# Another order for the first half of a two-layer hybrid block: strands picked by an estimated clock per engine, and bias rows in three bf16 pieces

### What is the reference?

```python
q, k, v = x @ Wq + bq, x @ Wk + bk, x @ Wv + bv     # per head, 16 heads of 16
k = k / (norm(k) + 1e-6)
beta = sigmoid(x @ Wbeta + bbeta)
def _step(Sm, (q_t, k_t, v_t, beta_t)):
    delta = v_t - Sm @ k_t
    Sm = Sm + beta_t * outer(delta, k_t)
    return Sm, Sm @ q_t
x = x + delta_rule(layernorm(x)) @ Wo + bo
x = x + experts(layernorm(x))
x = x + attention(layernorm(x))
x = x + experts(layernorm(x))
```

### What was edited?

The generator `project` is split in five: `normalise`, `project`, `scale`, `relate` and `fetch`. The output rows, the first residual rows and the shared expert get generators of their own (`rows`, `lift`, `shares`). The credits are gone: `put` keeps an estimated clock per engine from a table of estimated durations, a strand is available when the time at which its last stage ended is not past TensorE's clock, and `turn_of` takes the first available strand of a list in order of priority, with the expert tiles let in at least every 2.7 us. The output product of a step is put ahead of the copy of the new state. The bias rows, 1 x 784 and 1 x 256 in float32, are split once into three bf16 rows, and added with a product over three rows of ones in bf16; the copy of the values is scaled in place. The second half of the list is put as before.

```diff
+HOP, SLACK, EVERY = 0.25, 0.6, 2.7
+LOADS = 3.2
+TAKES = {
+    "ln_stat": [("DVE", 1.1)], "ln_rstd": [("POOL", 1.7)], "ln_norm": [("ACT", 1.2)], "ln_turn": [("PE", 0.5)],
...
+    "k_sum": [("DVE", 0.45)], "k_pow": [("POOL", 7.2)], "k_scale": [("DVE", 0.9)],
...
+}
...
     def put(*stage):
         order.append(stage)
+        if stage[0].startswith("t_"):
+            moment[0] = free["PE"]
+        for engine, us in TAKES.get(stage[0], ()):
+            begin = moment[0] if engine == "DMA" else max(free[engine], moment[0])
+            moment[0] = free[engine] = begin + us
+        moment[0] += hop[0]
+
+    def ready(*key):
+        return done.get(key, free["PE"] + 1.0) <= free["PE"]
+
+    def turn_of(strands):
+        now = free["PE"]
+        live = [t for t in strands if not t.done]
+        able = [t for t in live if t.at <= now and (t is not solving or free["DVE"] <= now)]
+        t = able[0] if able else min(live, key=lambda t: t.at)
+        if streams[1] in able and now - paced[0] > EVERY:
+            t, paced[0] = streams[1], now
+        free["PE"] = max(now, t.at)
+        moment[0], n = t.at, len(order)
+        hop[0] = HOP if t is strands[0] else SLACK
+        t.step()
+        if len(order) == n:
+            t.at = free["PE"] + 0.2
+        elif t is streams[1]:
+            t.at = free["PE"]
+        else:
+            t.at = moment[0]
...
-    def project():
+    def normalise():
         for n in range(NT // 2):
+            while len(blocks) > 1:
+                yield LIGHT
...
+    def project():
+        for m in range(NT):
+            while not blocks or (m >= NR and m - NR not in chained) or m - 2 > max(split, default=m):
+                yield LIGHT
...
+    def scale():
+        for m in range(NT):
+            while not ready("square", m):
+                yield LIGHT
+            put("k_pow", m)
...
+    def relate():
+        for m in range(NT):
+            while not ready("split", m):
+                yield LIGHT
...
+    def fetch():
+        for n in range(NT // 2):
+            while not ready("sent", 2 * n + 1) or n - 2 > max(solved, default=n):
                 yield LIGHT
             put("d_fetch", n)
...
-    ahead, inverse, state = Strand(project()), Strand(solve()), Strand(chain())
-    while not state.done:
-        state.step()
-        streams[0].run(HEAD_RATE)
-        streams[1].run(TILE_RATE)
-        streams[2].run(SUM_RATE)
-        ahead.run(PROJECT_RATE)
-        inverse.run(INVERSE_RATE)
-        zeros.run(0.5)
-    while NB - 1 not in added:
-        advance()
+    both, solving = Strand(shares()), Strand(solve())
+    main = [Strand(chain()), Strand(rows()), Strand(relate()), Strand(scale()), Strand(project()), solving, Strand(fetch()), Strand(normalise()),
+            Strand(lift())]
+    rest = [streams[0], both, streams[2], streams[1], zeros]
+    while not all(t.done for t in main):
+        turn_of(main + rest)
+    while not both.done:
+        turn_of(rest)
     put("second_setup")
...
-                o = e.matmul(psum[:, mi, 0:w], ones[:, :], bA[0:1, cols], start=False, stop=True)
+                o = e.matmul(psum[:, mi, 0:w], onesb[0:3, :], pieces[0:3, cols], start=False, stop=True)
...
-                e.matmul(psum[:, mi, 256:512], ones[:, :], boA[0:1, :], start=False, stop=True).then_inc(s["ow"], 1)
+                e.matmul(psum[:, mi, 256:512], onesb[0:3, :], pieces[0:3, 784:1040], start=False,
+                         stop=True).then_inc(s["ow"], 1)
```

More of the change, by code:

```diff
@@ L1 @@
 import math
-from collections import Counter
+from collections import Counter, deque
 import numpy as np
@@ L44 @@
 LIGHT = 0.35
-HEAD_RATE, TILE_RATE, SUM_RATE, PROJECT_RATE, INVERSE_RATE = 1.4, 1.0, 0.7, 1.4, 1.1
+HOP, SLACK, EVERY = 0.25, 0.6, 2.7
+LOADS = 3.2
+TAKES = {
+    "ln_stat": [("DVE", 1.1)], "ln_rstd": [("POOL", 1.7)], "ln_norm": [("ACT", 1.2)], "ln_turn": [("PE", 0.5)],
+    "ln_out": [("ACT", 0.6)], "p_in": [("SP", 0.5), ("DMA", LOADS)],
+    "p_qk": [("PE", 2.1)], "p_qk_out": [("ACT", 1.0)], "p_v": [("PE", 1.2)], "p_v_out": [("ACT", 0.6)],
+    "k_sum": [("DVE", 0.45)], "k_pow": [("POOL", 7.2)], "k_scale": [("DVE", 0.9)],
+    "k_turn": [("DVE", 1.2)], "k_split": [("ACT", 1.0), ("POOL", 0.3)], "d_pairs": [("PE", 1.2)],
+    "d_keep": [("ACT", 0.4), ("DVE", 0.2)], "d_send": [("SP", 0.5), ("DMA", LOADS)],
+    "d_fetch": [("SP", 8.0), ("DMA", LOADS)], "d_row": [("DVE", 0.7)], "d_back": [("SP", 0.5), ("DMA", LOADS)],
+    "d_inverse": [("SP", 4.0), ("DMA", LOADS)],
+    "s_read": [("PE", 1.2)], "s_rest": [("DVE", 0.95)], "s_solve": [("PE", 1.1)], "s_took": [("ACT", 0.4)],
+    "s_add": [("PE", 1.2)], "s_new": [("DVE", 0.7)], "d_out": [("PE", 1.2)], "s_rows": [("DVE", 0.45)],
+    "o_in": [("SP", 0.5)], "o_turn": [("PE", 0.35)], "o_copy": [("ACT", 0.4)], "o_proj": [("PE", 1.1)],
+    "o_add": [("DVE", 0.45)], "g_log": [("PE", 1.9)], "g_score": [("ACT", 0.3), ("POOL", 1.0)], "g_top": [("DVE", 3.0)],
+    "g_rest": [("DVE", 1.5)], "g_pick": [("DVE", 3.0)], "g_up": [("PE", 1.8)], "g_act": [("ACT", 0.9)],
+    "g_gate": [("DVE", 0.9)], "g_down": [("PE", 1.0)], "g_res": [("DVE", 0.8)],
+    "r_count": [("PE", 2.2)], "r_tiles": [("DVE", 1.5)], "r_base": [("PE", 0.5)], "r_key": [("DVE", 1.5)],
+    "r_ends": [("DVE", 1.5)], "r_expert": [("PE", 0.5)], "r_place": [("DVE", 2.0)], "r_index": [("DVE", 1.0)],
+    "r_weight": [("DVE", 1.0)], "x_row": [("POOL", 0.7)], "x_move": [("POOL", 4.2)], "y_gather": [("POOL", 1.1)],
+    "zero": [("SP", 0.5), ("DMA", 9.0)], "y_in": [("SP", 0.5)], "y_sum": [("DVE", 0.5)], "y_store": [("SP", 0.5)],
+    "t_turn": [("PE", 0.25)], "t_up": [("PE", 0.95)], "t_down": [("PE", 0.5)], "t_in": [("SP", 0.5)],
+    "t_weight": [("SP", 0.6)], "t_out": [("SP", 0.5)], "t_turned": [("ACT", 0.4)], "t_gate": [("DVE", 0.6)],
+}
 SCATTER, SPACE = 1.3, 2
@@ L91, in __init__ @@
     def __init__(self, gen):
-        self.gen, self.done, self.result, self.credit = gen, False, None, 0.0
+        self.gen, self.done, self.result, self.credit, self.at = gen, False, None, 0.0, 0.0
     def step(self):
@@ L129, in stages, with mark @@
     order = []
+    free, moment, hop = Counter(), [0.0], [HOP]
     def put(*stage):
         order.append(stage)
+        if stage[0].startswith("t_"):
[4 more added lines that the diff above has]
+        moment[0] += hop[0]
+    done, paced = {}, [0.0]
+    def mark(*key):
+        done[key] = moment[0]
+    def ready(*key):
[17 more added lines that the diff above has]
+            t.at = moment[0]
     misc = Slots([4, 5, 7, 0, 1, 2, 3])
@@ L179, in stages @@
     pblk, pT = Slots([0, 1]), Slots([0, 1])
-    added, chained, prepared, sent = {}, set(), set(), set()
-    def project():
+    added, chained = {}, set()
+    blocks, split = deque(), set()
+    def normalise():
         for n in range(NT // 2):
+            while len(blocks) > 1:
+                yield LIGHT
             bi, bf = yield from pblk.take()
@@ L190, in project @@
             pblk.give(bi, "xt", xt)
-            for m in (2 * n, 2 * n + 1):
-                while m >= NR and m - NR not in chained:
-                    yield LIGHT
+            blocks.append((xi, xt))
+    def project():
+        for m in range(NT):
+            while not blocks or (m >= NR and m - NR not in chained) or m - 2 > max(split, default=m):
+                yield LIGHT
+            xi, xt = blocks[0]
+            mi, mf = yield from misc.take()
+            put("p_qk", m, xi, xt, mi, mf)
+            yield LIGHT
+            put("p_qk_out", m, mi)
+            misc.give(mi, "pke", m + 1)
+            mi, mf = yield from misc.take()
+            put("p_v", m, xi, xt, mi, mf)
+            if m % 2:
+                pT.give(xi, "pvm", m + 1)
+                blocks.popleft()
+            yield LIGHT
+            put("p_v_out", m, mi)
+            misc.give(mi, "pve", m + 1)
+            yield LIGHT
+            put("k_sum", m)
+            mark("square", m)
+            yield LIGHT
@@ new lines, in scale @@
+    def scale():
+        for m in range(NT):
+            while not ready("square", m):
+                yield LIGHT
+            put("k_pow", m)
+            yield LIGHT
+            put("k_scale", m)
+            yield LIGHT
+            put("k_turn", m)
+            yield LIGHT
+            put("k_split", m)
+            split.add(m)
+            mark("split", m)
+            yield LIGHT
+    def relate():
+        for m in range(NT):
+            while not ready("split", m):
+                yield LIGHT
+            for half in range(2):
@@ L194, in project @@
                 mi, mf = yield from misc.take()
-                put("p_qk", m, xi, xt, mi, mf)
+                put("d_pairs", m, half, mi, mf)
                 yield LIGHT
[L197 to L200, removed]
+                put("d_keep", m, half, mi)
+                misc.give(mi, "ae", 2 * m + half + 1)
                 yield LIGHT
-                put("p_v_out", m, mi)
@@ L203, in project @@
```

(131 more changed lines are left out.)

3 lines of the change are left out of this document (1 added, 2 removed).

### What did one profiled run look like?

How to read it: one execution, slowest core, us unless ns; L and a number is a source line. 1 busy time by engine, 2 the same in 40 slices (tenths; PEclk the granted TensorE clock), 3 DMA queues, 4 the chain that set the end, 5 groups by cost and what they waited for, 6 DMA issues and landing times.

```text
span 6212.1 us, 150267 instructions
## 1 busy us (share of the span) xinstructions
PE 4090.0 (66%) x60200; PEld 2930.7 (47%) x60200; DVE 2513.4 (40%) x7127; ACT 2006.5 (32%) x5010; POOL 2072.2 (33%) x3065
## 2 busy tenths in 40 slices
PE   3455555476663565653567786688877878888775
PEld 2333333355442354542356553456554556665554
DVE  2322222232232322332322376456665656776333
ACT  1111111122210121210122365456555546665343
POOL 2212114411125511125420035432346242344545
PEclk7656565578775677775578898799998998999897
DMA  2221111233322333322234441233343333343556
GB/s 85 57 67 50 25 24 47 58 93 100 94 69 82 93 101 93 93 66 86 82 103 124 126 135 55 95 110 95 102 153 98 104 118 108 108 141 116 191 181 183
DMA packets 702688, 606.96 MB, mean 98 GB/s; under 512 B 337712, under 2 KB 581552, under 8 KB 701360
## 3 DMA queue, kind: packets, MB, share of 16 engines
q1 hardware_dynamic: 652848, 463.05, 26.4%
q0 software_dynamic: 49152, 134.28, 6.7%
HBM read 363.47 MB, written 233.57 MB: 96 GB/s over the span
## 4 chain that ended last, share of the span: by engine, by line
issue 30%; PE 26%; POOL 16%; DVE 12%; ACT 5%; SPq 4%; DMA 4%; another core or an unknown queue 1%; DVEq 0%; POOLq 0%; ACTq 0%
POOL region L1787 6%; PE psum L1186 4%; POOL xbuck L1851 4%; SPq L1902 4%; PE psum L942 3%; DVE region L1386 3%; PE psum L1033 2%; PE psum L1203 2%; POOL yg L1860 2%; DMA pairs<-region 1%; PE psum L1178 1%; PE psum L1086 1%; PE psum L1168 1%; PE psum L1118 1%
## 5 line engine op out<-in xcount | busy, mean ns | idle before, releaser
L1186 PE MATMUL psum<-xgT,w 128*128 128x128 f32 x4304 | 685.3, 309 | 73.1 <-issue 26.4
L1860 POOL DMA_INDIRECT yg<-ybuck,words x512 | 511.4, 999 | 656.2 <-DVE acc L1559 473.9
L1186 PEld LDWEIGHTS psum<-xgT,w 128*128 128x128 f32 x4304 | 614.4, 218 | 124.5 <-issue 112.3
L1851 POOL DMA_INDIRECT xbuck<-srow,words x512 | 509.8, 996 | 151.9 <-issue 141.9
L942 PE MATMUL psum<-region 32*32 32x64 f32 x8192 | 258.6, 296 | 445.1 <-POOL region L1801 389.3
L919 PE MATMUL psum<-w_ident,xn 128*128 128x128 f32 x512 | 107.8, 347 | 653.7 <-ACT xn L1576 648.5
L1386 DVE TENSOR_REDUCE region<-psum 128x1 f32<-128x384 f32 (+3 forms) x704 | 418.1, 634 | 145.1 <-PE psum L1058 140.6
L1689 ACT ACTIVATE region<-psum 128x512 f32<-128x512 f32 (+3 forms) x1024 | 391.8, 453 | 202.5 <-PE psum L1075 182.9
L942 PEld LDWEIGHTS psum<-region 32*32 32x32 f32 x8192 | 215.4, 158 | 487.9 <-POOL region L1801 402.0
L1832 POOL TENSOR_SCALAR_AFFINE_SELECT region<-region 128x128 f32<-128x128 f32 x1024 | 290.3, 303 | 461.1 <-ACT region L1689 451.2
L1203 PE MATMUL psum<-w_w2T,hid 128*128 x1076 | 381.4, 440 | 85.9 <-DVE hid L1549 44.1
(11 more groups left out here) (224 smaller groups left out, 8572.8 us busy)
## 6 DMA issues: line engine op xcount, KB each, us to landing
w<-in_w13T SPq DMA_DIRECT2D x538, 256.0 KB
xg<-xbuck SPq DMA_DIRECT2D x662, 128.0 KB
ybuck<-yrow SPq DMA_DIRECT2D x662, 128.0 KB
xbuck<-x SPq DMA_DIRECT2D x40, 512.0 KB, 4.5
pairs<-region SPq DMA_DIRECT2D x64, 256.0 KB
region<-pairs SPq DMA_DIRECT2D x512, 16.0 KB, 1.9
inverse<-region SPq DMA_DIRECT2D x32, 256.0 KB, 2.3
region<-inverse SPq DMA_DIRECT2D x512, 16.0 KB, 2.0
```

The lines of the kernel that those rows point to most:

```text
L1186: o = e.matmul(psum[:, mi, half], w13[I % 3][:, k, half], xgT[I % 2][:, k, :], start=(k == 0), stop=(k == 1), skip_group_check=True)
L1851: e.indirect_dma_start(xbuck[g % 2], bass.IndirectOffsetOnAxis(ap=posu[g % 2][:, J - ROWS0[g], k:k + 1], axis=0), srow[J % 2], None).then_ ...
L1860: e.indirect_dma_start(yg[y % 5], None, ybuck[g % 2][0:TILES_OF[g] * 128, :], bass.IndirectOffsetOnAxis(ap=posu[g % 2][:, j, k:k + 1], axi ...
```

### What were the times without the change?

| what | value |
|---|---|
| median of 3 runs | 6216.98 us |
| time of the profiled execution | 6213.35 us |
| its span | 6212.1 us |
| TensorE busy (matmuls) | 4090.0 us, 66% |
| VectorE busy | 2513.4 us, 40% |
| ScalarE busy | 2006.5 us, 32% |
| GpSimd busy | 2072.2 us, 33% |
| mean granted TensorE clock | 0.78 of full speed |
| state reads (s_read) end | between 3300 and 3600 us |
| chain that ended last, "issue" | 30% of the span |

### What was predicted before the run?

Order of the work, not an engine, was taken to bound the first layer's delta rule. Waits 420 plus bias products 50 us, 470 scaled to 540, less about 100 returned: net 440 off 6,217, so 5,780 us, range 5,480 to 6,090.

### What happened to the run time?

Change in run time: -14.0%.

The changed kernel takes 5344.39 us (median of 8 runs, 5336.35 to 5353.9) against 6218.06 us before (median of 8, 6199.73 to 6237.31): ratio 0.8597, 95% interval 0.8582 to 0.8612, 874 us less.

A forecast was written before the change was run, and what follows sets the result against it.

The forecast's parts named there:

- I take half back.: First layer's delta rule: half of TensorE's 841 us of two waits recovered, 420 us, as queues stay in order and estimates miss.
- two waits of TensorE: First layer's delta rule: 525.8 us at the norm's transposes and 314.8 us at the pair products, open to other work.
- That queues stay in order: First layer's delta rule: a reason, with estimates that miss, for taking back only 420 of 841 us of waits.
- The term that was put at nothing: TensorE's busy time in the first layer's delta rule: only the bias products were counted as falling, by 100 us.
- the clock only as a risk: First layer's steps: TensorE's granted clock moves between 0.59 and 0.80 while estimates are fixed, so strands called ready are not.
- The bias products: 117.5 + 57.4 us; two float32 records each become one bf16 record: 100 us less busy time, 50 on the path.
- What goes back: About 100 us lost again: scatter stretches hold GpSimd in order, and expert tiles move into a half where TensorE is fuller.
- The way to a slower end: First layer's steps: in-order queues block on strands wrongly called ready; 57 instead of 53 us, 256 us more; slower 0.11.

### Why was the prediction wrong?

The forecast was 5,780 us with a range of 5,480 to 6,090; the kernel takes 5344.39, 874 us less than before instead of 440. The direction and the mechanism held, the sizes did not.

The main cause, shown: the new order of the stages fills TensorE's queue where it waited. With the new order alone, and the bias rows as before, the kernel took 5417.14 us, ratio 0.8700, where the whole change has 0.8597. That is 798 us, where the prediction had put some 380 on the order: half of the waits, 481 us when scaled to the whole first half, less 100 that go back. It takes both parts of the order: with the work cut into the new strands but advanced by the fixed credits of before the kernel took 5776.24 us, with one strand picked by the estimated clocks 5915.66 us, with the old order 6082.08 us (all three with the new bias rows).

**The step that failed: "I take half back."** The prediction opened two waits of TensorE to other work, the one for the normalised block at the norm's transposes and the one for the split keys at the pair products, together 841 us of a stretch of 3,100 us. It counted on half, 420 (481 when scaled), since queues stay in order and the estimates miss. The half was a guess, and no row stood behind it. With the new order alone the two waits fell from 1,002 to 212 us in the first half (until the last output projection of the first layer); other waits grew by 89 us, so TensorE waited 701 us less, not 481. With the whole change they fell from 1,002 to 263 us, others grew by 121, and 619 us of waiting are gone. Estimates that miss turned out to cost little: with every duration set to 1.0 us the ratio was still 0.8826, about 142 us short of the full gain.

That queues stay in order was right. The Trainium skill states that the queues of ScalarE, VectorE and GpSimd are strictly first in, first out and that matmuls start in program order (PSUM — Partial Sum Buffer, section "Engine vs sequencer instructions"). The trace agrees for TensorE: before the change, in one stretch, it stood idle for 16.17 us before transposes whose input was late; the state update behind them had its last operand at 626.34 us and started as they ended, at 643.11.

**The term that was put at nothing.** The sum took waiting time, and of busy time only the bias products. With the new order alone, whose bias products are those of before, TensorE's busy time in the first half still fell by 132 us (1,998 to 1,867). These 132 us and the 701 us of waiting are the 833 us by which that kernel's first half is shorter. With the whole change busy time fell by 314 us, of which the bias products are 133. The largest other part is the 8,192 pair products: 258.6 us before, 212.8 with the order alone, 211.6 with the whole change, and 260.4 with the bias rows alone. Rows of the kernel before show what the clock does to them: the 128 of one step took 3.64 us at a granted clock of 0.50, behind 8.27 us without work (from 620.35 us on), and 1.99 us at 0.99 where other products ran right before them (from 1,269.44 us on). That is, at the two levels of 1.2 and 2.4 GHz. The prediction named the clock only as a risk; its mean over the first half rose from 0.69 to 0.75, in a TensorE that was busy 66% instead of 57% of the time. Not all products gained (the projection's own products went from 278.3 to 285.0 us, the solve with the small inverse from 114.3 to 140.8), and some heads of the experts moved behind the first half (208 instead of 240 records of the shared expert's first product). How much of the 132 us the clock accounts for, no run shows.

**The bias products.** The prediction put 100 us less busy time and 50 on the path. Their busy time fell by 133 us. On the path the new bias rows, with the values scaled in place, were worth 133 us under the old order (6215.4 to 6082.08) and 73 under the new one (5417.14 to 5344.39). Under the old order it was more than thought: the waits at the transposes and at the pair products stayed about as long as they were (613.0 and 389.3 us against 624.0 and 397.8), so nearly all of the saving came through.

**What goes back.** About 100 us was expected to be returned, by stretches in which the scatter to the experts holds GpSimd and by expert tiles pushed past the end of the steps. The stretch between the halves did grow, by 165 us, but the attention half shrank by 100, so 65 us went back on balance.

**The way to a slower end** was that the estimates are fixed while the clock moves, so that each queue blocks on strands wrongly called ready and a step takes 57 us. A step took 40.2 us, and even flat estimates left 43.2 (2,764 us by 64).

Open: what exactly the estimated durations buy over flat ones, since the 142 us do not show up in one wait; what the clock gave back; and what the output rows, the first residual rows and the shared expert in generators of their own, and the output product put earlier, give by themselves.

### What carries over to other kernels?

Where no engine is busy and one of them waits hundreds of microseconds at a few lines, ask what stands behind those lines in its queue: if it is independent work, the order is the cost. Here 740 of 1,002 us at two such lines went, and 121 us came back as waits at other lines. Look at the queue that issues the loads as well: a block's load stood behind 7.68 us of other issues. Cut the list of work into strands at the places where a slow engine or a transfer is waited for, and pick by estimated clocks: here the two together gave 738 us where each alone gave 306 and 166. The estimates did not have to be good here: flat ones kept five sixths of the gain.

### What did the runs show of the hardware?

Float32 products with one row took as long as full ones. In the kernel before, a record of the bias product, 1 row by 512 or 272 columns, took 387 to 1,218 ns, median 587; one of the projection's own, with 128 rows and the same columns, took 392 to 1,222, median 592. Each such product has two records. As three rows of bf16 in the changed kernel it has one, of 284 to 603 ns, median 384. Each of these groups mixes both column counts and both levels of the clock.
